# Attention inside a fused transformer layer: projection units in banks of their own, one PSUM place for O and the denominators, denominators gathered by block from the sync engine's queue

### Which function is being tuned?

```python
def attn(x, Wq, bq, Wk, bk, Wv, bv, Wo, bo):        # x: 8 x 2048 x 1024
    q, k, v = (heads(x @ W + b) for W, b in ((Wq, bq), (Wk, bk), (Wv, bv)))
    q, k = rope(q), rope(k)
    scores = einsum('bnqd,bnkd->bnqk', q, k) / sqrt(64)
    p = softmax(where(causal, scores, -1e9))
    return merge(einsum('bnqk,bnkd->bnqd', p, v)) @ Wo + bo

def ffn(x, w_gate, w_up, w_down):                   # 1024 -> 2816 -> 1024
    gate, y = fp4_linear(x, w_gate), fp4_linear(x, w_up)
    return fp4_linear(silu(gate) * y, w_down)       # both operands through FP4

x = x + attn(layernorm(x), ...)
x = x + ffn(layernorm(x), ...)
```

### Which lines change?

Units get ps3, one bank each, and scores alternate in ps0 and ps1 by themselves. A unit is cut into pieces: three matmuls in a full step, two or one in the narrower steps on the diagonal; the order of the units stays. O and the denominators have one place, ps2, so that a block's first product waits for the eviction of the O before it, and the ones matmuls, now always for two chunks at once, for that of the denominators. ACT evicts a block one step after its last exponential, where it was two. The denominators of a block go to one of three SBUF buffers, and SP, not ACT, gathers them after every block, in pieces of 8 elements per partition where there were 32. For every pair the sum and the inverse still run once (in the last pair by block), but at later places in the orders of SP and DVE.

```diff
-QK_AT = {1: (0, 0), 5: (0, 1), 8: (0, 2), 12: (0, 3),
-         15: (1, 0), 19: (1, 1), 22: (1, 2), 26: (1, 3)}
-V_AT = {10: 0, 28: 1, 32: 2, 36: 3}
 
 ABS_AT = {1: 0, 5: 1, 10: 2, 15: 3, 22: 4, 28: 5, 32: 6}
+MM_STEP = {0: 3, 128: 2, 256: 1, 384: 1}
...
+def pair_pieces(p):
+
+    todo = [(u, 9 if u[0] == "v" else 8) for u in pair_units(p)]
+    pieces, done, at = [], [], 0
+    for qb, kc in STEPS:
+        room, now, fin = MM_STEP[off_diag(qb, kc)], [], []
+        while room and todo:
+            u, n = todo[0]
+            k = min(room, n - at)
+            now.append((u, at, at + k))
+            room, at = room - k, at + k
+            if at == n:
+                fin.append(u)
+                todo.pop(0)
+                at = 0
+        pieces.append(now)
+        done.append(fin)
+    assert not todo
+    return pieces, done
...
-    PB = [PS[2 + i].ap()[:, 0:512].bitcast(BF16) for i in range(2)]
+    UB = [PS[3].ap()[:, 0:512], PS[3].ap()[:, 512:1024]]
+    PB = [PS[2].ap()[:, 512 * i:512 * i + 512].bitcast(BF16)
+          for i in range(2)]
...
-    den = at("den", OFF_Q, [128, S], F32)
+    den = [at(f"den{i}", OFF_Q + 2048 * i, [128, 512], F32)
+           for i in range(3)]
...
+            def gather(b):
+
+                p, qb = divmod(b, 4)
+                sp.wait_ge(act_den, b + 1)
+                if p >= 2 and qb == 0:
+                    sp.wait_ge(dve_drcp, p - 1)
+                for h in range(2):
+                    for e in range(2):
+                        r = 64 * e + 32 * h
+                        sp.dma_start(
+                            out=dn[p % 2].ap()[64 * h:64 * h + 64, e,
+                                               8 * qb:8 * qb + 8],
+                            in_=den[b % 3].ap()[r:r + 1, :].rearrange(
+                                "o (p f) -> o p f", f=8)
+                        ).then_inc(l_den[b % 3], 16)
...
@@ -500,31 +561,47 @@
 
             for p in range(NP):
                 w0 = W_ATT + W_PAIR * p
+                last = p == NP - 1
                 w_slot(w0)
                 if p == 0:
                     swap0(3)
+                else:
+                    gather(4 * p - 1)
                 w_slot(w0 + 1)
-                if p:
-                    scatter(p - 1, 0, S)
-                    spread(p - 1, 2 * p - 2, 0, S // 2, 0, 2 * p - 2)
+                gather(4 * p)
+                if last:
+                    scatter(p - 1)
                 w_slot(w0 + 2)
-                if p == NP - 1:
-                    scatter(NP - 1, 0, 512)
+                if last:
+                    spread(p - 1, 2 * p - 2)
+                elif p:
+                    scatter(p - 1)
+                if not last:
+                    swap(p + 1, 0)
                 w_slot(w0 + 3)
-                if p + 1 < NP:
-                    swap(p + 1, 0)
-                if p:
-                    spread(p - 1, 2 * p - 1, S // 2, S, 0, 2 * p - 1)
+                gather(4 * p + 1)
+                if 0 < p < NP - 1:
+                    spread(p - 1, 2 * p - 2)
+                if last:
+                    spread(p - 1, 2 * p - 1)
                 w_slot(w0 + 4)
-                if p == NP - 1:
-                    spread(NP - 1, N_MULT, 0, 512, 0, N_MULT)
+                if last:
+                    block_scatter(0)
+                    block_spread(0)
+                else:
+                    swap(p + 1, 1)
+                w_slot(w0 + 5)
+                gather(4 * p + 2)
+                if 0 < p < NP - 1:
+                    spread(p - 1, 2 * p - 1)
+                if last:
+                    block_scatter(1)
                     block_spread(1)
-                w_slot(w0 + 5)
-                if p + 1 < NP:
-                    swap(p + 1, 1)
                 w_slot(w0 + 6)
...
+            def unit_mm(u, first, end):
+
+                n = UNIT_N[u]
+                o = UB[n % 2]
+                if first == 0 and n >= 2:
+                    te.wait_ge(act_unit, n - 1)
...
+                    for kc in range(first, end):
+                        mm = te.matmul(
+                            o, wqk[p % 2].ap()[:, kc, which * 128:
+                                               which * 128 + 128],
+                            xlT.ap()[:, kc, tb * 512:(tb + 1) * 512],
+                            start=(kc == 0), stop=(kc == KC - 1))
+                    if end == KC:
+                        mm.then_inc(pe_unit, 1)
 
...
+                if n >= 2:
+                    te.wait_ge(act_exp, n - 1)
...
             def av(p, s):
+
                 n = NS * p + s
                 qb, kc = STEPS[s]
                 b = 4 * p + qb
-                od, o = PS[2 + b % 2].ap(), off_diag(qb, kc)
+                od, o = PS[2].ap(), off_diag(qb, kc)
                 last = kc == 4 * qb + 3
-                wait_ring(RING["s", n] + 1)
-                if kc == 0 and b >= 2:
-                    te.wait_ge(act_od, b - 1)
+                if kc == 0 and b:
+                    te.wait_ge(act_o, b)
                 for h in range(2):
                     mm = te.matmul(
                         od[64 * h:64 * h + 64, o:512],
                         vat.ap()[:, p + 1, kc, 64 * h:64 * h + 64],
                         PT[n % NPT].ap()[:, h, o:512], start=(kc == 0),
                         stop=last, skip_group_check=True)
-                if qb == 0:
-                    mm = ones(n, 0, kc, qb, od, last)
-                    if kc == 0:
-                        te.matmul(od[64:128, 512:1024], zero64[:],
-                                  PT[n % NPT].ap()[:, 0, :], start=True,
-                                  stop=True, skip_group_check=True)
-                elif kc % 2:
-                    ones(n - 1, 0, kc - 1, qb, od, last)
-                    mm = ones(n, 1, kc, qb, od, last)
+                if kc == 1 and b:
+                    te.wait_ge(act_den, b)
+                if kc == 1 and qb == 0:
+                    te.matmul(od[64:128, 512:1024], zero64[:],
+                              PT[(n - 1) % NPT].ap()[:, 0, :], start=True,
+                              stop=False, skip_group_check=True)
+                if kc % 2:
+                    ones(n - 1, 0, kc - 1, qb, kc == 1, last)
+                    mm = ones(n, 1, kc, qb, kc == 1 and qb > 0, last)
                 if last:
                     mm.then_inc(pe_block, 1)
...
             def od_evict(b):
                 p, qb = divmod(b, 4)
-                sl = slice(qb * 512, qb * 512 + 512)
-                od = PS[2 + b % 2].ap()
                 c.wait_ge(pe_block, b + 1)
-                c.copy(attnT[:, p, sl], od[:, 0:512])
-                if p and qb == 0:
-                    c.wait_ge(l_den[(p - 1) % 2], 64 * ((p - 1) // 2 + 1))
-                c.copy(den[:, sl], od[:, 512:1024]).then_inc(act_od, 1)
-                if p == NP - 1:
-                    gather(p + qb, 512 * qb, 512 * qb + 512, b + 1)
-                elif qb == 3:
-                    gather(p, 0, S, b + 1)
+                c.copy(attnT[:, p, qb * 512:qb * 512 + 512],
+                       PS[2].ap()[:, 0:512]).then_inc(act_o, 1)
+                if b >= 3:
+                    c.wait_ge(l_den[b % 3], 64 * (b // 3))
+                c.copy(den[b % 3][:], PS[2].ap()[:, 512:1024]
+                       ).then_inc(act_den, 1)
...
             c.wait_ge(dve_const, 1)
-            for n in range(NS * NP + 2):
+            for n in range(NS * NP + 1):
                 p, s = divmod(n, NS)
                 if p < NP:
                     exps(p, s)
-                    j = ABS_AT.get(s)
-                    if j is not None:
-                        w_abs_(W_ATT + 1 + W_PAIR * p + j)
-                if n >= 2 and (n - 2) % NS in LAST:
-                    od_evict(4 * ((n - 2) // NS) + LAST[(n - 2) % NS])
-                if p < 4 and s in V_AT:
-                    v_evict(4 * p + V_AT[s], 1)
-                if p + 1 < NP and s in QK_AT:
-                    qk_evict(p + 1, *QK_AT[s])
+                if n and (n - 1) % NS in LAST:
+                    od_evict(4 * ((n - 1) // NS) + LAST[(n - 1) % NS])
+                if p < NP:
+                    if s in ABS_AT:
+                        w_abs_(W_ATT + 1 + W_PAIR * p + ABS_AT[s])
+                    for u in ENDED[p][s]:
+                        unit_evict(u)
...
+            def den_recip(p):
+                k = p % 2
+                for b in range(4 * p + 1, 4 * p + 4):
+                    v.wait_ge(l_den[b % 3], 64 * (b // 3 + 1))
+                if p >= 2:
...
@@ -1300,38 +1374,44 @@
 
             for p in range(NP):
                 w0 = W_ATT + W_PAIR * p
+                last = p == NP - 1
                 if p == 0:
                     rope0(2)
                 w_slot(w0)
                 w_slot(w0 + 1)
                 if p == 0:
                     rope0(3)
+                if last:
+                    den_recip(p - 1)
+                w_slot(w0 + 2)
```

(30 more changed lines are left out.)

### What did one profiled run look like?

How to read it: one execution, slowest core, us unless ns; L and a number is a source line. 1 busy time by engine, 2 the same in 40 slices (tenths; PEclk the granted TensorE clock), 3 DMA queues, 4 the chain that set the end, 5 groups by cost and what they waited for, 6 DMA issues and landing times.

```text
span 1248.8 us, 17192 instructions; the slowest of 8 cores (1214.7 to 1248.8 us)
## 1 busy us (share of the span) xinstructions
PE 1065.3 (85%) x5640; PEld 436.1 (35%) x5640; DVE 996.0 (80%) x967; ACT 722.3 (58%) x920; POOL 151.9 (12%) x145
## 2 busy tenths in 40 slices
PE   1898989898998878885379657999999999999996
PEld 1343333233332322321123212444444444444442
DVE  4598778577786968885486775799999999999974
ACT  3667868677787968794383345534444444344430
POOL 1011111101111111111111100111111111111110
PEclk9899989899898989996589877999999999999998
DMA  9947586767868586558878676213432332333322
GB/s 217 249 110 160 136 129 149 114 136 121 176 136 159 149 110 157 108 142 88 141 148 246 193 187 221 67 32 91 80 81 66 66 77 66 66 66 66 82 61 57
DMA packets 175783, 153.13 MB, mean 123 GB/s; under 512 B 143440, under 2 KB 147536, under 8 KB 174928
## 3 DMA queue, kind: packets, MB, share of 16 engines
q1 hardware_dynamic: 164096, 126.59, 44.5%
q0 software_dynamic: 4912, 13.64, 8.3%
q10 hardware_dynamic: 6688, 11.80, 3.2%
HBM read 94.98 MB, written 25.82 MB: 97 GB/s over the span
## 4 chain that ended last, share of the span: by engine, by line
PE 57%; DMA 12%; ACT 11%; issue 9%; DVE 6%; ACTq 2%; POOL 1%; SPq 1%; DVEq 0%; POOLq 0%
PE ps L718 12%; PE ps L729 12%; PE ps L747 11%; PE ps L610 8%; ACT PT L825 6%; DMA dn<-den 6%; PE ps L628 4%; DMA x_a<-x 4%; PE ps L661 4%; PE ps L597 3%; PE ps L645 2%; ACTq L841 2%; PE ps L635 2%; ACT qy L801 1%; ACT qk L814 1%
## 5 line engine op out<-in xcount | busy, mean ns | idle before, releaser
L825 ACT ACTIVATE PT<-ps,nb 128x1024 bf16<-128x1024 f32 (+1 forms) x320 | 301.3, 991 | 38.2 <-PE ps L635 12.9
L628 PE MATMUL ps<-qk 64*128 64x512 bf16 (+3 forms) x640 | 123.9, 380 | 86.9 <-ACT PT L825 55.2
L718 PE MATMUL ps<-wgT,xqT 128*128 128x512 bf16 (+1 forms) x768 | 170.8, 366 | 7.1 <-DMA xqT<-xqb 6.4
L729 PE MATMUL ps<-wuT,xqT 128*128 128x512 bf16 (+1 forms) x768 | 169.0, 363 | 0.0
L747 PE MATMUL ps<-wdT,hqT 128*128 128x512 bf16 x704 | 160.4, 385 | 6.9 <-DMA hqT<-hqb 6.9
L1401 POOL TENSOR_SCALAR qs_bmc<-qs_bm 128x64 f32<-128x64 f32 (+1 forms) x68 | 81.0, 1190 | 602.7 <-DVE qs_bm L1031 602.7
L610 PE MATMUL ps<-xlT,wqk 128*128 128x512 bf16 x512 | 135.4, 412 | 15.1 <-ACT PT L825 13.3
L661 PE MATMUL ps<-PT,vat 128*64 128x512 bf16 (+3 forms) x640 | 128.1, 397 | 0.0
L920 ACT ACTIVATE h_u<-ps,rstd 128x512 f32<-128x512 f32 (+1 forms) x96 | 62.3, 648 | 103.3 <-PE ps L718 103.3
L1052 DVE SCALAR_TENSOR_TENSOR qx<-qy,qx 128x1024 f32<-128x1024 f32 (+1 forms) x68 | 80.5, 1184 | 46.1 <-ACT qy L801 46.0
L924 ACT ACTIVATE h_y<-ps,rstd 128x512 f32<-128x512 f32 (+1 forms) x96 | 62.5, 651 | 77.3 <-PE ps L729 77.1
(11 more groups left out here) (89 smaller groups left out, 1339.1 us busy)
## 6 DMA issues: line engine op xcount, KB each, us to landing
qx<-wu SPq DMA_DIRECT2D x22, 512.0 KB, 4.6
qx<-wg SPq DMA_DIRECT2D x22, 512.0 KB, 5.4
x_a<-x SPq DMA_DIRECT2D x16, 512.0 KB, 19.5
qx<-wd SPq DMA_DIRECT2D x16, 512.0 KB, 4.3
out<-x_t SPq DMA_DIRECT2D x16, 512.0 KB, 2.8
sw<-qk SPq DMA_DIRECT2D x56, 128.0 KB, 2.8
rb<-rscr SPq DMA_DIRECT2D x28, 256.0 KB, 4.8
xscr<-x_t ACTq DMA_DIRECT2D x12, 512.0 KB, 4.4
```

The lines of the kernel that those rows point to most:

```text
L628: mm = te.matmul(ps[:, 512 * h + o:512 * h + 512], q[sl, 1, kc * 128:(kc + 1) * 128], q[sl, 0, qb * 512 + o:(qb + 1) * 512], start=True, s ...
L718: mm = te.matmul(g_bank[k][:, 0:cn], xqT[t % 2].ap()[:, kc, :], wgT.ap()[:, n0:n1, kc, :], start=(kc == 0), stop=(kc == KC - 1))
L729: mm = te.matmul(u_bank[k][:, 0:cn], xqT[t % 2].ap()[:, kc, :], wuT.ap()[:, n0:n1, kc, :], start=(kc == 0), stop=(kc == KC - 1))
L825: c.activation(PT[n % NPT].ap()[:, :, o:512], PS[r % 2].ap().rearrange("p (h f) -> p h f", h=2)[:, :, o:512], AFT.Exp, bias=nb12.ap(), sca ...
```

### What were the times without the change?

| what | value |
|---|---|
| time, median of 3 runs | 1244.66 us (1242.19 to 1250.91) |
| the profiled execution, its own time | 1250.63 us |
| the profiled execution, its span on the slowest core | 1248.8 us |
| spans of the eight cores | 1214.7 to 1248.8 us |
| PE busy | 1065.3 us (85%) |
| DVE busy | 996.0 us (80%) |
| ACT busy | 722.3 us (58%) |
| first to last product with V (attention) | 102.7 to 655.2 us |
| the chain that ended last | PE 57%, DMA 12%, ACT 11%, issue 9%, DVE 6% |
| of that, the denominators' transfer (dn from den) | 6% |
| of that, PE on the Q and K projection | 8% |

### What did the forecast say?

Attention was taken as bound by PE, DVE and ACT waiting for each other in fixed orders, not by one engine. Terms 20 + 10 + 12 - 8 - 8 = 26 us, from 1244.7, gave about 1218 us, range 1192 to 1246.

### What happened to the run time?

The kernel now needs 2.8% less time.

The changed kernel took 1212.55 us in the median of 5 runs (1207.65 to 1233.76); the kernel before took 1244.07 us beside it. The ratio is 0.972, 95% interval 0.968 to 0.976, so about 35 us less. (It leaves out executions in which one die ran at a lower clock than the other, and so differs a little from the ratio of the medians.)

What follows compares the result with a forecast made beforehand.

Steps and rivals of the forecast that it cites:

- ACT stands 31.2 us before it may overwrite the denominators, at six pair changes; count 20: Pair changes: three block buffers nearly remove ACT's 31.2 us wait for the whole pair's gather; 20 us gained.
- DVE stood 49.8 us on the same gather, mostly at the same times: DVE's wait for the denominators' gather, mostly coinciding with ACT's; only the last pair was counted extra, at 10 us.
- DVE's rotations move ahead, a loss of 8 us: Rotations precede a weight job while Q ends three steps later; DVE and SP wait, about 8 us over seven pairs.
- The last pair gains 10 us: Last pair, where DVE's wait for the gather starves everything: another 10 us gained.
- Pieces and own banks, 12 us: Projection units leave the scores' ring, cutting ACT's 30.0 us wait and PE's 49.5 us for exponentials; 12 us gained.
- One place for O, 8 us, or 38 if fully exposed: PE waits for O's eviction, 19 us over 32 blocks, more than half hidden: 8 us lost; both evictions exposed, 38.
- the bad case that was named: Both evictions exposed 32 times, 38 us, and half the 42 us back: about 1262 us; slower by over 1%, chance 0.14.
- The forecast had the smaller pieces land later: Denominators' gather: smaller pieces land later, but three buffers give at least twelve steps; no size given.

### Why was the prediction right, and where its steps were not?

The forecast was 1218 us, faster, from 42 us of waits removed and 16 us added. The kernel took 1212.55 us (1244.07 before, ratio 0.972). The direction and nearly the size were right, but several terms were not. That the sum came near is partly luck: a gain of 10 us that did not come and 16 us of costs of which little showed nearly cancel.

**The main cause is the denominators' new scheme.** With everything else of the change kept and only the denominators put back, the kernel took 1244.5 us, ratio 1.001: the whole gain was gone. With the new denominators alone in the old kernel it took 1222.84 us, 19 us less. The new scheme works in two ways, in the main in different pairs.

First, ACT no longer issues the gather. In the old trace four transfers kept it from computing for 2.6 us at a pair change. In the kernel with the denominators put back, 13.5 us of ACT's idle time in five pair changes were put down to issuing and only 2.5 us to waiting for the gather. The gather taken off ACT, with the old places kept on DVE and SP, brought 18 us, most of it in pairs 0 to 2.

Second, the sum and what hangs on it stand later in the orders of DVE and SP. With the gather off ACT but the old places kept, DVE stood 16.5 us before the sum and 24.9 us before weights between 165 and 510 us, and ACT waited 14.5 us for DVE. In the changed kernel these are 0, 6.3 and 1.2 us. The later places alone, with the gather still on ACT, brought 11 us, all in pairs 4 to 6. There DVE had not stood before the sum between 165 and 510 us; what went is its wait for weights, 9.7 us, and SP's for the inverse on its way out, 21.1 us. Which of the moved places does it, and how much is DVE's order and how much SP's, was not separated. Both ways together brought about 35 us.

**"ACT stands 31.2 us before it may overwrite the denominators, at six pair changes; count 20."** Taking the gather off ACT brought 18 us, so the size was about right, but by luck: the reading was not. The longest of these waits, 22.3 us, is most of the sum, and it was at the change to the last pair, where nothing was won. In the five others it was 9.0 us. What the term left out is the time in which ACT issues transfers, which is not counted as busy: 15.5 us of idle time in five changes was put down to issue.

**"DVE stood 49.8 us on the same gather, mostly at the same times", counted at nothing outside the last pair.** In the five other pair changes DVE stood 26.0 us where ACT stood 9.0, so it was not the same time. In the kernel before neither ACT nor PE shows a wait for DVE in these changes, so what it cost there by itself is not shown. With ACT freed of the gather and the old places kept, ACT waited 14.5 us for DVE, so the stand had to go for the whole gain to come.

**"DVE's rotations move ahead, a loss of 8 us."** The wait came as forecast: DVE waits 11.0 us, in seven waits, for the swapped halves. But the rotations are one part of a reordering that as a whole gains. With the old order the changed kernel took 1222.31 us, 10 us more by the medians and 17 by the ratios, and the sum had only a loss for it, the largest error in it. What the rotations cost or bring by themselves was not tested.

**"The last pair gains 10 us."** It did not. Last pair and output projection together took 191.7 us before and 193.3 after. In the last pair DVE waits 21.5 us (23.8 before) for the gather of the pair before, in a stretch where the transfer engines' share is 1.00. In both kernels a load of 2 MB, the output weights, is in flight all that time (29.9 us before, 31.0 after), and DVE goes on within 3 us of its landing. So the load may be what holds up the gather; that was not tested. Kernels with part of the change undone had this stage at 182 to 191 us, in one profiled execution each; why the changed kernel is at the upper end was not settled.

**"Pieces and own banks, 12 us."** Right in size, and without the pieces it is gone: whole units in the new banks took 1223.05 us, 10 us more by the medians and 14 by the ratios. What the banks bring by themselves was not tested. And it is a gain only beside the new denominators; with the old ones pieces, banks and the one place for O together gave nothing.

**"One place for O, 8 us, or 38 if fully exposed."** In the changed kernel PE waited 0.6 us for evictions of O and ACT 16.9 us for blocks to end. Alone in the old kernel, with eviction a step earlier, it cost 27 us, nearer to the bad case that was named, but not by its mechanism: there too PE waited next to nothing for an eviction of O (0.8 us), while its wait for exponentials more than doubled, from 11.0 to 24.2 us. Pieces and banks made up for it: all three with the old denominators came out even.

**Why the gain ends at 33 us in seven pairs.** In the first four pairs PE is now the limit; in pairs 4 to 6, which have no projection of V, no engine is full (between 450 and 520 us DVE is busy for 64.73 and PE for 62.53 of 70 us). Two stretches of 69 and 62 us, pair 1 in the kernel before and after (columns: length; busy PE, PEld, DVE, ACT, POOL; PE clock, DMA share, GB/s):

```profile
167.00:236.00 69.00, 61.96 (x376) 22.15 (x374) 51.33 (x54) 53.88 (x67) 8.30 (x8) 0.95 0.71 140
```

```profile
165.00:227.00 62.00, 60.24 (x376) 19.41 (x376) 50.79 (x52) 53.91 (x69) 8.30 (x8) 1.00 0.75 152
```

The same 376 matmuls leave PE idle for 7.0 us before and 1.8 us after, and keep it busy for 1.7 us less. Of the gain, part is clock: in pairs 0 to 3 the records of the granted clock have PE at the lower of its two levels (1.2 GHz, against 2.4) for 21.4 us in the mean of the cores before, for none after, and for 18.8 us with the denominators put back. The lower level follows the stalls: on the slowest core before, the clock fell 3 to 5 us after each of the first six pair changes. In the chain of waits of the kernel before (start, length, what), eight projection matmuls took 2.75 us shortly after a wait of 10.7 us for the gather, and 1.90 us a little later:

```profile
444.12 10.71 DMA dn<-den
...
458.73 2.75 PE ps L610 x8
...
465.31 1.90 PE ps L610 x8
```

The Trainium skill, "TensorE: Matmul & The Clock Gate", Part 1, says that the default state is throttled and activity releases it. The trace agrees: the granted clock was 0.55 of full speed in a stretch of the last pair where PE was busy for 43.01 of 70 us, and 1.00 in one at mid-attention where it was busy for 68.06.

### What carries over to other kernels?

An engine's transfer instructions do not count as busy, but they hold its order: look for idle time with "issue" as its releaser before leaving transfers on an engine that others wait for. In a fixed order, an early consumer of a slow transfer blocks all that stands behind it, so place it a step later than the data needs, also where nobody visibly waits for it yet: here ACT's wait for DVE, 14.5 us, showed only once ACT was freed of the gather. Read the longest wait of a row, not only its sum, and undo parts singly and together: pieces, banks and the one place for O were worth nothing beside the old denominators, and 10 us (by the medians, 15 by the ratios) beside the new ones.

### What did the runs show of the hardware that was not expected?

The forecast had the smaller pieces land later. The medians on the page say the opposite, but they compare different moments. The lines give the gathers' issues (how many, ns shortest/median/longest, first and last start) and their landing. Before, 28 of the 44 are for whole pairs, in pieces of 32 elements, and 16 for the last pair's blocks:

```profile
L841 ACTq DMA_DIRECT2D dn<-den x44: 470/618/1845, 166.9 to 658.8; - x44
...
DMA to landing us min/median/max: 1.7/7.5/28.2
```

After, all are by block, in pieces of 8 elements:

```profile
L466 SPq DMA_DIRECT2D dn<-den x128: 477/596/15270, 109.8 to 615.4; - x128
...
DMA to landing us min/median/max: 1.8/3.1/29.4
```

Each transfer now moves 512 elements instead of mostly 2048, and the median landing fell from 7.5 to 3.1 us. But before, 28 of 44 were issued at a pair change; after, 28 of 128. At the pair changes the median landing on the slowest core is 8.4 us after and 8.1 before, and over the eight cores it is 7.1 to 10.1 us after and 4.8 to 9.1 before. So a quarter of the bytes landed no sooner there, on seven of the eight cores later, as the forecast had it. At all other block ends the same small transfers landed in 2.9 us (median).

The moment counts more here than the size. At the first five pair changes the Q and K weights for a coming pair are being loaded (after, from 222.1 to 234.7 us for the gather issued at 225.5), and the four transfers of a gather land in 7.8 to 9.4 us (median of the four, slowest core); at the sixth no such load is in flight, and they land in 1.8 us (2.8 before). That the loads are the cause was not tested, nor what the smaller pieces and the other queue add. The waits went by later places and more buffers, not by faster transfers.

One issue costs about 0.6 us on either engine (618 and 596 ns), though one on SP took 15.3 us, in the last pair, where the transfer engines' share is 1.00. The Trainium skill, "DMA: Bandwidth & Descriptors", under "Issuing engines are not separate DMA queues", says that another issuing engine saves only the time to initiate a transfer. The trace agrees as far as it goes: at the pair changes the landing is no shorter from SP than it was from ACT. For this kernel that time alone is no small thing: 2.4 us of ACT or more at every pair change, on an engine on which PE waits.
